# Recurrent attention loop: compact softmax arithmetic, another placement of its steps, and attention parts written without a DMA

### Which function is being tuned?

```python
for _ in range(NUM_ITERS):              # 3
    sn = rmsnorm(slots, slot_norm_w)
    q_proj = sn @ Wq.T
    scores = jnp.einsum('bkd,bmd->bkm', q_proj, k_proj) * SCALE
    attn = jax.nn.softmax(scores, axis=-2)
    attn = attn / (jnp.sum(attn, axis=-1, keepdims=True) + EPS)
    updates = jnp.einsum('bkm,bmd->bkd', attn, v_proj)
    slots = gru_cell(updates, slots, gru_wih, gru_whh, gru_bih, gru_bhh)
```

### What was edited?

- The sums over the context are made with tokens on partitions: eight matmuls of 2 columns each in place of two of 512. The result has 16 columns (`NB`), its reciprocal is taken there, and it is then turned and spread over the rows by the matrix that also spreads the rms.
- The two spreading products are made in fp32r, with a high and a low part in one pass (rows 0 to 15 and 32 to 47), in place of fp32.
- The steps of the softmax stand at other places between the units on TensorE, ScalarE and VectorE; the whole attention of a pair is now made within the other pair's half iteration.
- VectorE writes the low attention part itself to the other batch's partitions; the DMA is gone.
- VectorE mixes old and new state once for each group, 1024 elements wide, in place of once for each unit.
- ScalarE squares the new slots in place of GpSimd.

The diff, cut to its core. Where only the new lines of a rewritten function stand, the old ones are in the listing above.

```diff
-
-                def move_low(s, pair, h):
-
-                    sp.wait_ge(v_alo, 2 * s + h + 1)
-                    for b in range(2):
-                        sp.dma_start(attn[rows_of(1 - b), pair, b, h * GROUP:(h + 1) * GROUP].bitcast(F32),
-                                     attn_lo[rows_of(b), :].bitcast(F32)).then_inc(d_alo, 16)
-
-                with sp.Fori(0, ITERS) as it:
-                    for pair in range(PAIRS):
-                        for h in range(2):
-                            move_low(2 * it + pair, pair, h)
-                sp.wait_ge(d_alo, 32 * 2 * PAIRS * ITERS)
-
...
+                def scores(s, pair, split_before, first=False):
+
+                    if not first:
+                        pe.wait_ge(v_attn, 2 * s)
...
-                    nc.tensor.transpose(rms_b[0:GPP * BLK, 0:P], rms[:, :], ident[:, :]).then_inc(m_rmst, 1)
+                    nc.tensor.transpose(rms_b[:, 0:P], rms_parts[:, :], ident[:, :]).then_inc(m_rmst, 1)
...
                     pe.wait_ge(v_rsum, s + 1)
+                    for c in range(2 * BLK):
+                        last = nc.tensor.matmul(csum_t.rearrange("p (b c) -> p b c", b=2)[:, :, c],
+                                                expo[:, c * P:(c + 1) * P], rsum[:, :], start=True, stop=True)
+                    last.then_inc(m_csum, 1)
+
+                def turn_rec(s):
+
+                    pe.wait_ge(v_recd, s + 1)
+                    nc.tensor.transpose(rms_b[:, 0:P], rec_parts[:, :], ident[:, :]).then_inc(m_rect, 1)
+
+                def spread_rec(s):
+
+                    pe.wait_ge(v_dia2, s + 1)
                     for h in range(2):
-                        nc.tensor.matmul(score[:, h, :], rsum[:, :], expo[:, h * GROUP:(h + 1) * GROUP],
-                                         start=True, stop=True).then_inc(m_csum, 1)
+                        nc.tensor.matmul(score[:, h, :], pick_group[:, h, :], spread[:, :, :].rearrange("p b t -> p (b t)"),
+                                         start=True, stop=True).then_inc(m_rec, 1)
...
-
                         sum_squares(pe, first_run - 1, 1 - pair, GPP - 1, (v_ms, s))
                         scores(s, 1 - pair, first_run - GPP)
-                    gru_unit(it, pair, 1, 0, (lambda: turn_rms(s)) if softmax else None)
-                    if softmax:
-                        spread_rms(s, 0)
-                    gru_unit(it, pair, 1, 1)
+                        turn_rms(s)
+                    gru_unit(it, pair, 1, 0, (lambda: spread_rms(s, 0)) if softmax else None)
                     if softmax:
                         spread_rms(s, 1)
+                    gru_unit(it, pair, 1, 1)
                     if more:
                         sum_squares(pe, first_run, pair, 0, (v_ms, s + 1))
-                    gru_unit(it, pair, 2, 0)
-                    gru_unit(it, pair, 2, 1)
+                    gru_unit(it, pair, 2, 0, (lambda: column_sums(s)) if softmax else None)
                     if softmax:
-                        column_sums(s)
+                        turn_rec(s)
+                    gru_unit(it, pair, 2, 1, (lambda: spread_rec(s)) if softmax else None)
...
+                def squares(it, pair, g4):
+
+                    g = pair * GPP + g4
+                    act.wait_ge(s_ss, it * G + g + G - 1)
+                    nc.scalar.activation(square[:, g % 2, :, :], slots[:, :, tokens(pair, g4)],
+                                         ACT.Square).then_inc(s_sqa, 1)
...
+                    gru_unit(it, pair, 0, 0, None, (last_high, last_squares) if softmax else ())
+                    gru_unit(it, pair, 0, 1)
+                    if softmax:
+                        gru_unit(it, pair, 1, 0, lambda: copy_rms(s, 0), high(0), (lambda: copy_rms(s, 1), *square(0)))
+                        gru_unit(it, pair, 1, 1, None, (lambda: exponentials(s),))
                     else:
+                        gru_unit(it, pair, 1, 0, None, high(0), square(0))
+                        gru_unit(it, pair, 1, 1)
+                    gru_unit(it, pair, 2, 0, None, high(1), square(1))
+                    gru_unit(it, pair, 2, 1, None, tuple((lambda h=h: attention_hi(s, 1 - pair, h)) for h in range(2)) if softmax else ())
+                    gru_unit(it, pair, 3, 0, None, high(2), square(2))
...
+                def gru_group(it, pair, g4, first=(), second=()):
+
+
+                    g = it * G + pair * GPP + g4
                     sl = tokens(pair, g4)
+                    for c, between in enumerate((first, second)):
+                        u = it * UNITS + (pair * GPP + g4) * 2 + c
+                        dve.wait_ge(a_r, u + 2)
+                        dve.wait_ge(a_h, u + 2)
+                        nc.vector.scalar_tensor_tensor(pre[:, :], tr[:, c, :], 1.0, hb[:, c, :], ALU.add,
+                                                       ALU.mult).then_inc(v_q, 1)
+                        dve.wait_ge(v_q, u + 3)
+                        dve.wait_ge(m_x, u + 1)
+                        nc.vector.tensor_tensor(pre[:, :], pre[:, :], gate_x[:, :], ALU.add).then_inc(v_pre, 1)
+                        for step in between:
+                            step()
                     dve.wait_ge(a_n, u + 1)
+                    nc.vector.tensor_tensor(dif[:, :, :], slots[:, :, sl], nn[:, :, :], ALU.subtract).then_inc(v_mix, 1)
+                    dve.wait_ge(v_mix, 2 * g + 1)
                     dve.wait_ge(a_z, u + 2)
+                    nc.vector.scalar_tensor_tensor(dif[:, :, :], tz[:, g4 % 2, :, :], 1.0, dif[:, :, :], ALU.add,
                                                    ALU.mult).then_inc(v_mix, 1)
+                    dve.wait_ge(v_mix, 2 * g + 2)
+                    nc.vector.scalar_tensor_tensor(slots[:, :, sl], dif[:, :, :], 0.5, nn[:, :, :], ALU.mult,
                                                    ALU.add).then_inc(v_new, 1)
...
+                def two_parts(parts, full, v_high, count, v_done):
+
+                    high, low = parts[:, 0:NB].bitcast(F32R), parts[:, LOW:NR].bitcast(F32R)
+                    nc.vector.tensor_copy(high, full[:, :]).then_inc(v_high, 1)
+                    dve.wait_ge(v_high, count)
+                    nc.vector.tensor_tensor(low, full[:, :], parts[:, 0:NB], ALU.subtract).then_inc(v_done, 1)
+
+                def own_columns(done):
+
+                    nc.vector.tensor_tensor(
+                        spread[0:NR, :, :], own_block[:, :, :],
+                        rms_b[0:NR, 0:P].rearrange("p (a q) -> p a q", a=1).to_broadcast([NR, BLK, P]),
+                        ALU.mult).then_inc(done, 1)
 
                 def spread_steps(s):
...
-                    nc.vector.tensor_scalar(rsum[:, :], half_mask[:, :], rden[:, :], None, ALU.mult).then_inc(v_rsum, 1)
+                    nc.vector.tensor_scalar(rsum[:, :], batch_mask[:, :], rden[:, :], None, ALU.mult).then_inc(v_rsum, 1)
...
-                def csum_reciprocal(s, h, part):
-
-                    dve.wait_ge(a_csum, 2 * s + h + 1)
-                    cols = slice(part * GROUP // 2, (part + 1) * GROUP // 2)
-                    nc.vector.reciprocal(csum_c[:, h, cols], csum_c[:, h, cols]).then_inc(v_rec, 1)
+                def csum_reciprocal(s):
+
+                    dve.wait_ge(m_csum, s + 1)
+                    nc.vector.tensor_scalar(csum_e[:, :], csum_t, ATTN_EPS, None, ALU.add).then_inc(v_rec, 1)
+                    dve.wait_ge(v_rec, 3 * s + 1)
+                    nc.vector.reciprocal(rec[:, :], csum_e[:, :]).then_inc(v_rec, 1)
+                    dve.wait_ge(v_rec, 3 * s + 2)
+                    two_parts(rec_parts, rec, v_rec, 3 * (s + 1), v_recd)
+
+                def spread_reciprocal(s):
+
+                    dve.wait_ge(m_rect, s + 1)
+                    own_columns(v_dia2)
 
                 def attention_half(s, h):
-                    dve.wait_ge(v_rec, 4 * s + 2 * h + 2)
-                    nc.vector.scalar_tensor_tensor(expo[:, half_of(h)], expo[:, half_of(h)], rden[:, :], csum_c[:, h, :],
+                    dve.wait_ge(m_rec, 2 * s + h + 1)
+                    nc.vector.scalar_tensor_tensor(expo[:, half_of(h)], expo[:, half_of(h)], rden[:, :], score[:, h, :],
                                                    ALU.mult, ALU.mult).then_inc(v_attn, 1)
...
-                def attention_lo(s, pair, h, first=False):
+                def attention_lo(s, pair, h):
                     dve.wait_ge(a_attn, 2 * s + h + 1)
-                    if not first:
-                        dve.wait_ge(d_alo, 32 * (2 * s + h))
                     for b in range(2):
-                        last = nc.vector.tensor_tensor(attn_lo[rows_of(b), :], expo[rows_of(b), half_of(h)],
+                        last = nc.vector.tensor_tensor(attn[rows_of(1 - b), pair, b, half_of(h)], expo[rows_of(b), half_of(h)],
                                                        attn[rows_of(b), pair, b, half_of(h)].bitcast(F32), ALU.subtract)
...
```

(120 more changed lines are left out.)

82 lines of the change are left out of this document (19 added, 63 removed).

### What does the profiler show before the change?

One profiled execution on the slowest core, in us unless ns is written; L12 is line 12 of the kernel. 1 busy time (PEld: TensorE's weight loads), 2 busy tenths in 40 slices (PEclk: granted clock), 3 DMA queues, 4 the chain that ended last, 5 costly groups with the idle time before them and its releaser, 6 DMA issues. The chain is left out here.

```text
span 1265.4 us, 18034 instructions
## 1 busy us (share of the span) xinstructions
PE 1140.1 (90%) x6000; PEld 952.3 (75%) x6000; DVE 880.7 (70%) x1618; ACT 567.6 (45%) x834; POOL 414.0 (33%) x319
## 2 busy tenths in 40 slices
PE   5659989898999864799997999999999999999995
PEld 3447767676777654688886888888888888888884
DVE  7586787878788669677894566666666666666652
ACT  4244545454545426423223544545454455454441
POOL 4242333333310024234353143334332343332331
PEclk9659999999999986899998999999999999999998
DMA  4200000000000034400014444444444444444421
GB/s 153 89 9 9 1 17 1 17 0 17 0 17 9 9 118 133 125 17 33 17 34 150 154 118 125 129 134 112 106 125 126 134 134 114 103 129 120 134 35 17
DMA packets 45603, 95.58 MB, mean 76 GB/s; under 512 B 11008, under 2 KB 36864, under 8 KB 41216
## 3 DMA queue, kind: packets, MB, share of 16 engines
q1 hardware_dynamic: 31808, 75.98, 18.1%
q0 software_dynamic: 12288, 17.31, 8.2%
q10 hardware_dynamic: 1472, 1.84, 0.4%
HBM read 74.11 MB, written 17.07 MB: 72 GB/s over the span
## 5 line engine op out<-in xcount | busy, mean ns | idle before, releaser
L1921 DVE SCALAR_TENSOR_TENSOR ehid<-eup,b_up,esilu 128x512 f32<-128x512 f32 x128 | 96.1, 751 | 180.9 <-PE eup L1790 164.7
L1758 POOL DMA_INDIRECT out_tokens<-yo,idx_out x64 | 114.9, 1796 | 240.5 <-DVE yo L1895 225.9
L1844 ACT ACTIVATE esilu<-egate,b_gate 128x512 f32<-128x512 f32 x128 | 87.7, 685 | 156.6 <-PE egate L1790 153.5
L1803 PE MATMUL edown<-w_hi,eh_hi 128*128 128x256 f32 x512 | 145.3, 284 | 0.0
L1803 PE MATMUL edown<-w_hi,eh_lo 128*128 128x256 f32 x512 | 144.3, 282 | 0.0
L1803 PE MATMUL edown<-w_lo,eh_hi 128*128 128x256 f32 x512 | 143.0, 279 | 0.0
L1853 ACT ACTIVATE eh_hi<-ehid 128x512 fp32r<-128x512 f32 x128 | 81.1, 633 | 114.9 <-DVE ehid L1921 114.9
L1873 DVE TENSOR_TENSOR w_lo<-raw,w_hi 128x768 fp32r<-128x768 f32 x128 | 121.2, 949 | 2.0 <-ACT w_hi L1833 2.0
L522 PE MATMUL gate_banks<-slots_hi,whh_hi 128*128 128x512 f32 x288 | 117.4, 408 | 4.6 <-ACT tr L660 4.5
L522 PE MATMUL gate_banks<-slots_hi,whh_lo 128*128 128x512 f32 x288 | 114.7, 398 | 0.0
L522 PE MATMUL gate_banks<-slots_lo,whh_hi 128*128 128x512 f32 x288 | 114.6, 398 | 0.0
(11 more groups left out here) (287 smaller groups left out, 2698.9 us busy)
## 6 DMA issues: line engine op xcount, KB each, us to landing
raw<-in_w_expert SPq DMA_DIRECT2D x32, 1536.0 KB
token_rows<-work SPq DMA_DIRECT2D x8, 512.0 KB, 3.2
out_tokens<-y SPq DMA_DIRECT2D x8, 512.0 KB, 3.0
attn<-attn_lo SPq DMA_DIRECT2D x24, 128.0 KB, 2.3
work<-in_x SPq DMA_DIRECT2D x4, 512.0 KB, 4.8
raw<-in_x SPq DMA_DIRECT2D x4, 512.0 KB, 6.7
b_down<-in_down_b SPq DMA_DIRECT2D x1, 2048.0 KB, 9.2
raw<-in_w_shared SPq DMA_DIRECT2D x1, 1536.0 KB, 11.3
```

Of the source, the lines that this page charges most:

```text
L1758: pool.indirect_dma_start(out, bass.IndirectOffsetOnAxis(idx_out[:, j:j + 1], 0), yo[:, j, :], None, compute_op=ALU.add).then_inc(g_add, 16)
L1803: last = nc.tensor.matmul(edown[:, j // 2, (j % 2) * D:(j % 2 + 1) * D], h[:, f % RING, tok], w[:, f, 4 * P:6 * P], start=(f == 0 and m == ...
L1844: nc.scalar.activation(esilu[:, f % 2, :], egate[:, f % 2, :], ACT.Silu, bias=b_gate[:, bass.ds(e, 1), f:f + 1].rearrange("p a b -> p (a b ...
L1921: nc.vector.scalar_tensor_tensor(ehid[:, f % 2, :], eup[:, f % 2, :], b_up[:, bass.ds(e, 1), f:f + 1].rearrange("p a b -> p (a b)"), esilu ...
```

### How fast was the old version?

| | |
|---|---|
| time, median of 3 runs (lowest to highest) | 1268.45 us (1265.12 to 1269.66) |
| the profiled execution: time / span | 1267.16 us / 1265.4 us |
| TensorE busy over the span | 1140.1 us (90%) |
| 200 to 280 us, in the loop (80 us): PE / DVE / ACT / POOL busy | 74.80 / 65.95 / 40.48 / 29.53 us |
| granted TensorE clock in that stretch | 1.00 |
| 0 to 120 us, ahead of the loop (120 us): PE / DVE busy | 77.46 / 86.04 us |
| granted TensorE clock in that stretch | 0.76 |

### What did the forecast say?

TensorE was taken to set the loop's time, busy 74.8 of 80 us. Gains of 22 us (waits and 4 us ahead of the loop) less 13 us of new work and waits gave 9 us: 1259 us, range 1245 to 1272.

### Did it help?

The edit saved 2.3% of the run time.

The changed kernel takes 1236.84 us (median of 4 runs, 1235.91 to 1238.57); the kernel before took 1266.78 us (median of 4). The ratio is 0.9765, 95% interval 0.9737 to 0.9794. The profiled spans are 1265.4 and 1234.2 us, 31.2 us apart.

What follows compares the result with a forecast made beforehand.

Steps and rivals of the forecast that it cites:

- The waits: TensorE's waits in the loop, 21.5 us in all: 7.7 us low part's DMA, 7.1 rms, 4.5 tanh, 2.2 mask.
- The wait of 4.5 us for the tanh: One wait of TensorE in the loop, most likely behind the late second attention half; taken as gone, 4.5 us.
- New work on TensorE: Each softmax: spreading saves 1.2 us, sums take 3.4 for 1.7, second spread and turn add 0.8; 8 us over six.
- The fp32 spreading: Spreading pass on TensorE: two fp32 records of about 0.43 us become one of 0.23, saving 1.2 us a softmax.
- The second spread and turn: Extra TensorE work in each softmax, put at 0.8 us.
- New waits at the reciprocal's turn: Reciprocal's chain stands behind VectorE's three-pass state mix; TensorE's turn comes about 0.8 us early each softmax, 4 us lost.
- The wider last state mix: At the end, the last state mix is twice as wide: 1 us lost.
- A saving of 4 us ahead of the loop: Ahead of the loop the first attention waits for four VectorE reciprocals of 1.7 us; about 4 us saved.
- The attention comes half a half iteration earlier and without the DMA: In the loop, TensorE's waits of 7.7 us for the low part's DMA and 4.5 us for the tanh go.
- VectorE's relief: VectorE loses 34.3 us of wide reciprocals and slow state mix halves; in the loop, off TensorE's path.
- The feared hold-up behind VectorE's spreading step: Spreading waits for the rms turn, state mix behind it; with late tanh, 4 us per loop softmax, about 1279 us; slower 0.11.

### Why was the prediction wrong?

The forecast was 1259 us (1245 to 1272): right in direction, and 22 us too high. The main cause of the measured gain is that TensorE's waits in the loop fell from 27.8 to 3.1 us, 24.7 us of a span shorter by 31.2 us; another 8.2 us are less work in the spreading of the rms, now in fp32r, against 2.6 us more for the sums. Two things took the waits away: VectorE's chains were put in the order in which TensorE needs them, and VectorE lost 33 us of wide reciprocals. With the old wide sums put back into the changed kernel, and ScalarE's steps in a good order, the waits were 16.1 us: 11.7 us of them went without the compact sums and 13.0 us with them. That kernel took 1246.4 us, with a loop 11.3 us longer than the changed kernel's and 22.2 us shorter than that of the kernel before. The order shows by itself too: with VectorE's rms chain moved ahead of the state mix in the kernel before, and nothing else changed, TensorE's wait of 7.1 us for it was gone, the loop was 7.2 us shorter and the kernel took 1259.8 us. Not run were the compact sums in the old order and the state mix by groups alone, so what these two are worth by themselves is open.

The forecast added up to 9 us gained. The step that failed most is the work on TensorE, put 13.5 us too dear; what is gained by waits was put 10.5 us too low (14.2 us net, measured 24.7); a gain of 4 us ahead of the loop, which did not come, goes the other way. Point by point:

- The waits, taken as 21.5 us of which 18.2 us go: too small. They were 27.8 us, measured from start to start. A row of 2.5 us for gate x's buffer was not counted, and rows hide 0.16 us of each wait because matmul records overlap. Nearly all of them went. The wait of 4.5 us for the tanh was rightly read: the tanh stood on ScalarE behind the copy of the late second attention half.
- New work on TensorE, put at 8 us: this step failed, and most. The work fell by 5.5 us in the loop. The sums on 2 columns were sized by the 0.19 us of a weight load's record, but such records follow each other every 0.106 us: 1.7 us a softmax, as much as the wide sums. The fp32 spreading was priced at 0.43 us a record and took 0.525 us, so the saving was 1.6 us a softmax, not 1.2. The second spread and turn took 0.55 us, not 0.8.
- New waits at the reciprocal's turn, put at 4 us: the place was right, the size not. It is 0.5 us in each of four softmaxes.
- The wider last state mix, put at 1 us behind the loop: right in kind, and 1.6 us.
- A saving of 4 us ahead of the loop, by shorter reciprocals for the first attention: 0. The loop starts at 93.0 us as before; the last things that TensorE waits for there are ScalarE's normalised tiles (3.5 us) and a sum of squares (2.8 us), not the attention. VectorE's time was taken off a path that did not end last.
- The attention comes half a half iteration earlier and without the DMA, so its waits go: they went, but the DMA had no part in it. With the DMA put back into the changed kernel the time over that of the kernel before was 0.9756, and is 0.9765 for the changed kernel itself. Taken out of the kernel before alone, the DMA's wait went over to the rms chain, TensorE stood still there for 3.9 us in one piece, and with the clock that fell behind it that kernel became slower by 1.0%.
- VectorE's relief, taken to be off TensorE's path: this was the wrong picture. At the start of each half iteration VectorE's chain set the time and TensorE waited for it twice, so relief there was worth as much as order.
- The feared hold-up behind VectorE's spreading step did not come: in the half iteration read, the mix behind it ended at 175.9 us, and the next step that needed VectorE was ready at 177.8 us.

The squares on ScalarE, which the forecast gave no price, were worth 8 us: given back to GpSimd they made the changed kernel take 1244.8 us. Of the 2.3 us lost behind the loop, 1.6 are the last mix; the other 0.7 are not explained.

### What carries over to other kernels?

Where one engine sets the time and shows several short waits, look for the engine they all hang on: taking one wait away alone may only lengthen the next one on the same chain, and a single long wait can cost more than two short ones of the same sum: here 3.9 us in one piece was followed by a fallen clock, which cost 12 us of the loop. Where records overlap, price an instruction by the distance from its start to the next one's, not by its recorded duration, both for work and for waits. In program order, put ahead the step that another engine needs soon, and behind it whatever waits: one exchange of two steps on ScalarE moved the loop by 16 us.

### What did the runs show of the hardware?

- The granted clock can fall behind a wait inside the loop. After TensorE stood still for 3.9 us in one piece (the kernel before without its DMA) or 4.6 us (the wide sums in the new order), the granted clock was at half, 1.2 GHz of 2.4, for 3.4 to 10.2 us, and products of 512 columns followed each other every 0.43 us in place of 0.23. The kernel before, with waits of about 2 us, ran from 97 to 417 us at full clock, but such waits are not safe either: with the squares on GpSimd the clock fell for 3.4 us behind two of four waits of 1.1 to 1.3 us from start to start, and with the wide sums in their better place behind two of the four of 2.2 us. Once, in the kernel before without its DMA, it fell again for 3.4 us with no wait just ahead, about 7 us after it had come back. Each of these is read from the one profiled execution of its kernel.
- VectorE's instructions lengthen beside GpSimd's: a low-part instruction of 64x512, with two inputs in SBUF, takes 0.69 us alone, and four took 6.75 us beside a square, a sum and a low part on GpSimd. One with a single input did too: a step of 128x16 of the rms chain took 1.88 us beside a square of 1.90 us that had begun just before it, and 0.18 us without one. The Trainium skill says in GPSIMD Engine Reference, Key points, that GpSimd shares its interfaces to SBUF with VectorE, with contention for VectorE instructions in a 2-port perf mode or with two SBUF inputs. For two inputs the traces agree; in which mode the step with one input ran, no run here shows.
- A large product in fp32 cost about four in fp32r. The spreading of 512 columns took two records of 0.525 us in fp32 and one of 0.233 us in fp32r, 4.5 times; the sums, with 128 rows in place of 16, took two of 0.43 us, 3.7 times. The Trainium skill, FP8 and Floating Point Precision, TensorE Precision Notes, gives four passes for true fp32; that fits both roughly, and why the one with fewer rows is slower was not tried.
- The records of small products mislead: fp32 weight loads of 128x128 with 1 or 2 columns behind them are recorded with 0.19 us each and follow each other every 0.106 us.
- A reciprocal of 128x256 takes 1.73 us on VectorE, where the other instructions of twice the width take 0.69 us.
